# Pixel slots of 128 rows, and norm weights folded by diagonal matmuls, in a vision-transformer token projection

**Profile.** The page is one execution under the profiler, slowest core; times in us unless marked ns, Lnnn a source line. Parts: engine busy times, 40 slices in busy tenths (PEclk is TensorE's granted clock), DMA queues, the critical chain, the costliest instruction groups (busy, mean ns, idle before and its releaser), DMA issues.

```text
span 215.8 us, 4795 instructions
## 1 busy us (share of the span) xinstructions
PE 176.9 (82%) x1759; PEld 137.7 (64%) x1759; DVE 141.0 (65%) x566; ACT 67.3 (31%) x126; POOL 69.8 (32%) x76
## 2 busy tenths in 40 slices
PE   0016664999999999888899989899799999999970
PEld 0012224997999977676688978797665555665660
DVE  0569995656555989999999866778223565555340
ACT  0007813401455434664445362641001310111100
POOL 4000940032100255656754212028200344333441
PEclk9999575899999999999999999999999999999997
DMA  5999998000799890000002960001260211210120
GB/s 131 245 238 255 271 233 265 13 2 0 192 299 244 342 434 39 2 3 6 0 3 73 214 153 0 3 2 50 70 181 24 58 48 43 57 37 20 40 55 18
DMA packets 8203, 23.52 MB, mean 109 GB/s; under 512 B 2978, under 2 KB 5741, under 8 KB 7765
## 3 DMA queue, kind: packets, MB, share of 16 engines
q1 hardware_dynamic: 7190, 21.21, 36.6%
q0 software_dynamic: 992, 2.02, 3.6%
HBM read 20.31 MB, written 2.91 MB: 108 GB/s over the span
## 4 chain that ended last, share of the span: by engine, by line
PE 57%; DVE 23%; DMA 8%; issue 5%; POOL 4%; SPq 1%; ACT 1%; POOLq 1%; DVEq 0%
PE ps L681 10%; PE ps L493 9%; PE ps L463 7%; PE ps L704 6%; DVE region_tokenizer L786 6%; DMA region_tokenizer<-xk_dram 5%; PE ps L575 5%; DVE work L895 4%; PE ps L525 3%; POOL xg_scratch L1351 3%; PE ps L506 3%; PE ps L693 3%; DVE work L884 2%; PE ps L724 2%; PE ps L516 2%
## 5 line engine op out<-in xcount | busy, mean ns | idle before, releaser
L681 PE MATMUL ps<-region_experts,work 96*64 (+1 forms) x64 | 22.4, 492 | 0.1
L683 PE MATMUL ps<-second_up_w,work 96*64 96x384 f32 (+1 forms) x64 | 22.4, 492 | 0.0
L1260 ACT ACTIVATE work<-ps 128x768 f32<-128x768 f32 x8 | 6.5, 812 | 48.8 <-PE ps L683 48.8
L463 PE MATMUL ps<-region_tokenizer 120*128 120x192 f32 (+1 forms) x80 | 16.1, 360 | 5.0 <-DVE region_tokenizer L786 5.0
L463 PEld LDWEIGHTS ps<-region_tokenizer 120*128 120x128 f32 (+1 forms) x80 | 14.3, 202 | 6.3 <-issue 6.0
L704 PE MATMUL ps<-region_experts,work 128*64 x96 | 17.0, 329 | 0.5 <-DVE work L1095 0.5
L706 PE MATMUL ps<-second_down_w,work 128*64 128x192 f32 x96 | 17.1, 329 | 0.0
L1360 POOL DMA_INDIRECT work<-acc_scratch,row_i x8 | 10.4, 1297 | 17.6 <-DMA out_dram<-work 15.5
L895 DVE MATCH_REPLACE8 work<-work 128x36 f32<-128x36 f32 x96 | 15.9, 176 | 0.0
L1368 POOL DMA_INDIRECT out_dram<-work,row_i x8 | 7.9, 990 | 23.8 <-DVE work L1104 21.2
L506 PE MATMUL ps<-cst,pblk 128*72 128x128 f32 x96 | 12.0, 274 | 4.4 <-POOL pblk L1321 4.4
(11 more groups left out here) (168 smaller groups left out, 446.2 us busy)
## 6 DMA issues: line engine op xcount, KB each, us to landing
region_experts<-w_dram SPq DMA_DIRECT2D x2, 2304.0 KB
region_experts<-w_dram SPq DMA_DIRECT2D x1, 4608.0 KB, 26.5
region_tokenizer<-pk_dram SPq DMA_DIRECT2D x5, 576.0 KB, 16.3
region_tokenizer<-xk_dram SPq DMA_DIRECT2D x4, 540.0 KB, 7.9
wq_s<-wqkv_dram SPq DMA_DIRECT2D x1, 1728.0 KB, 22.4
xg_scratch<-work SPq DMA_DIRECT2D x2, 388.0 KB
work<-xg_scratch SPq DMA_DIRECT2D x8, 96.0 KB, 2.0
wo_s<-wout_dram SPq DMA_DIRECT2D x1, 576.0 KB, 21.1
```

What stands on the lines that cost most here:

```text
L463: mm = nc.tensor.matmul(ps[0:rows(t), PROJ_BANK[t], 0:D], xc[0:ROWS, s, t * P:t * P + rows(t)], weff[0:ROWS, s, :], start=(s == 0), stop=( ...
L681: nc.tensor.matmul(ps[0:GS, c, 0:384], xT[par][0:n, k, 0:GS], w[0:n, bass.ds(e, 1), cols], start=(k == 0), stop=(k == 1))
L683: mm = nc.tensor.matmul(ps[GS:P, c, 0:384], xT[par][0:n, k, GS:P], wb1[par][0:n, k, cols], start=(k == 0), stop=(k == 1))
```

**Timings so far.**

- time, median of three: 217.36 us
- span of the profiled execution: 215.8 us
- PE busy: 176.9 us (82%)
- DVE (vector engine) busy: 141.0 us (65%)
- ACT (ScalarE) busy: 67.3 us (31%)
- POOL (GpSimd) busy: 69.8 us (32%)
- last pixels summed (DVE L766 ends): 15.1 us
- first norm-bias matmul (PE L425): 17.41 us
- vector engine's fold (DVE L786): 21.50 to 35.3 us
- first projection tile (PE L463) starts: 35.43 us

**Computes.**

```python
shifts = ((1, -1, 0, 0), (-1, 1, 0, 0), (0, 0, 1, -1), (0, 0, -1, 1))
xc = concatenate([x] + [_shift2d(x, s) for s in shifts], axis=1)
...
t = t.transpose(0, 2, 4, 3, 5, 1).reshape(B, h * w, p * p * C5)
mu = mean(t, axis=-1, keepdims=True)
var = mean(square(t - mu), axis=-1, keepdims=True)
tn = (t - mu) * rsqrt(var + 1e-05) * ln_weight + ln_bias
return einsum('bnk,dk->bnd', tn, proj_weight) + proj_bias
...
h = h + attention(layernorm(h))
h = h + experts(layernorm(h))
```

**Patch.** The 768 pixels lie in 6 slots of 128 rows; the 192 edge pixels in a slot of 128 and one of 64 rows. For each shift and slot a diagonal matrix of norm weights is made (12 on ScalarE, 18 on GpSimd), and TensorE multiplies it by the projection weights and sums over the five shifts in PSUM; the vector engine copies the sums out. The edge weights are scaled on ScalarE. The sums of squares come behind the first tile, the bias and the variance behind the second. Squares take the place of the pixels, and the norm vectors come inside the table of constants, whose first part is loaded ahead of the pixels.

```diff
-PROJ_BANK = (4, 5, 6, 1, 4)
-HN_BANK = (7, 0, 7, 5, 6)
+ACT_DIAGS = 2
+PROJ_BANK = (0, 4, 5, 1, 0)
+HN_BANK = (7, 6, 7, 5, 6)
+SLOT_ORDER = (6, 7, 0, 1, 2, 3, 4, 5)
...
         @block.sync
-            sp.dma_start(cst[:, first], consts[:, first]).then_inc(count_in, 16)
-            for i in range(4):
-                sp.dma_start(xs[0:ROWS, 2 * i:2 * i + 2], xk[:, 2 * i:2 * i + 2]).then_inc(x_in[i], 16)
-            sp.dma_start(lnw_s[0:ROWS], lnw).then_inc(lnw_in, 16)
-            sp.dma_start(lnb_s[0:ROWS], lnb).then_inc(lnw_in, 16)
+            sp.dma_start(cst[:, 0:EARLY_W], consts[:, 0:EARLY_W]).then_inc(early_in, 16)
+            for i in range(3):
+                sp.dma_start(xs[:, 2 * i:2 * i + 2], xk[:, 2 * i:2 * i + 2]).then_inc(x_in[i], 16)
+            sp.dma_start(xs[:, PS], xk[:, PS]).then_inc(x_in[3], 16)
+            sp.dma_start(xs[0:TOP, PS + 1], xh).then_inc(x_in[4], 16)
             for f in range(SHIFTS):
-                sp.dma_start(pw[0:PIX, f], pk[:, f]).then_inc(pw_in[f], 16)
+                sp.dma_start(pw[:, f], pk[:, f]).then_inc(pw_in[f], 16)
...
         @block.tensor
+            def fold_shift(f):
+
+                pe.wait_ge(pw_in[f], 16)
+                if f < ACT_DIAGS:
+                    pe.wait_ge(diag_act, (f + 1) * PS)
+                else:
+                    pe.wait_ge(diag_pool, f - ACT_DIAGS + 1)
+                for s in range(PS):
+                    mm = nc.tensor.matmul(ps[:, 3 + s // 2, s % 2 * D:(s % 2 + 1) * D], diags[:, f, s, :],
+                                          pw[:, f, s, :], start=(f == 0 and s % 2 == 0),
+                                          stop=(f == SHIFTS - 1), skip_group_check=True)
+                    if f == SHIFTS - 1 and s % 2 == 1:
+                        mm.then_inc(fold_mm, 1)
+            early = const("lnb")
             for f in range(SHIFTS):
+                fold_shift(f)
+                if f < SHIFTS - 1:
+                    for s in range(PS):
+                        bias_part(f * PS + s, early[:, f * PS + s:f * PS + s + 1], pw[:, f, s, :], P)
...
+            def squares(half_):
+                pe.wait_ge(sq_done, 2 * half_ + 2)
                 for s in range(XL):
                     o = 32 * (s % 4)
-                    mm = nc.tensor.matmul(ps[o:o + 32, 2, 0:D],
...
-            pe.wait_ge(xc_done, 2)
-            pe.wait_ge(fold, SHIFTS - 1)
...
             for t in range(TT):
+                if t == 0:
+                    pe.wait_ge(xc_done, 2)
+                    pe.wait_ge(edge_w, 2)
...
-                for s in range(XL):
-                    if s == POOL_SLOTS:
-                        pe.wait_ge(fold_pool, 2 * (SHIFTS - 1))
-                    if s == XL - 3 and t >= 2:
+                for i, s in enumerate(SLOT_ORDER):
+                    if t == 0 and s % 2 == 0 and s < PS:
+                        pe.wait_ge(fold_ev, s // 2 + 1)
+                    if i == XL - 3 and t >= 2:
...
                         transposes(t - 2, t - 1, HN_BANK[t - 2])
...
                 mm.then_inc(proj_mm, 1)
                 if t == 0:
+                    squares(0)
+                    squares(1)
+                if t == 1:
 
                     pe.wait_ge(small_in, 16 * 7)
                     pe.wait_ge(bias4_ev, 1)
...
         @block.vector
-            dve.wait_ge(first_w, XL)
-            for f in range(1, SHIFTS):
-                dve.wait_ge(pw_in[f], 16)
-                if f > 1:
-                    dve.wait_ge(fold, f - 1)
-                for s in range(POOL_SLOTS):
-                    c = f * XL + s
-                    ins = nc.vector.scalar_tensor_tensor(
-                        out=weff[0:PIX, s, :], in0=pw[0:PIX, f, s, :], scalar=lnw_s[0:PIX, c:c + 1],
-                        in1=weff[0:PIX, s, :], op0=ALU.mult, op1=ALU.add)
-                ins.then_inc(fold, 1)
+            for i in range(PS // 2):
+                dve.wait_ge(fold_mm, i + 1)
+                nc.vector.tensor_copy(weff[:, 2 * i:2 * i + 2, :],
+                                      ps[:, 3 + i, 0:2 * D].rearrange("p (s d) -> p s d", s=2))\
+                    .then_inc(fold_ev, 1)
             dve.wait_ge(small_in, 16 * 7)
...
         @block.scalar
-            act.wait_ge(lnw_in, 32)
-            act.wait_ge(pw_in[0], 16)
-            act.wait_ge(ph_in, 16)
-            for s in range(XL):
-                nc.scalar.activation(weff[0:ROWS, s, :], pw[0:ROWS, 0, s, :], ACT.Copy,
-                                           scale=lnw_s[0:ROWS, s:s + 1]).then_inc(first_w, 1)
-            act.wait_ge(xc_done, 2)
-            for s in range(XL):
-                nc.scalar.activation(sq[0:ROWS, s, :], xc[0:ROWS, s, :], ACT.Square).then_inc(sq_done, 1)
+            act.wait_ge(early_in, 16)
+            for f in range(ACT_DIAGS):
+                for s in range(PS):
+                    nc.scalar.activation(diags[:, f, s, :], const("ident"), ACT.Copy,
+                                         scale=const("lnw")[:, f * PS + s:f * PS + s + 1]).then_inc(diag_act, 1)
...
             act.wait_ge(bias4_mm, 1)
             nc.scalar.activation(bias4[:, :], ps[:, 2, 0:D], ACT.Copy).then_inc(bias4_ev, 1)
-            act.wait_ge(sq4_mm, 1)
+            act.wait_ge(sq4_mm, 2)
             nc.scalar.activation(sqsum.rearrange("p o (a n) -> p (o a) n", a=2), ps[:, 6:8, 0:288], ACT.Copy)\
                 .then_inc(sqsum_done, 1)
...
         @block.gpsimd
+            pool.wait_ge(early_in, 16)
+            for f in range(ACT_DIAGS, SHIFTS):
+                lnw = const("lnw")[:, f * PS:(f + 1) * PS]
+                nc.gpsimd.tensor_tensor(out=diags[:, f], in0=const("ident").unsqueeze(1).broadcast_to([P, PS, P]),
+                                        in1=lnw.unsqueeze(2).broadcast_to([P, PS, P]), op=ALU.mult)\
+                    .then_inc(diag_pool, 1)
...
-            pool.wait_ge(first_w, XL)
-            for f in range(1, SHIFTS):
-                pool.wait_ge(pw_in[f], 16)
...
```

More of the change, by code:

```diff
@@ L18 @@
 DH = D // 2
+PIXELS = C * PATCH * PATCH
+PS = PIXELS // 128
+EDGE = 4 * C * PATCH
 XL = 8
-PIX = C * PATCH * 2
-HALO = 4 * C * PATCH // XL
-ROWS = PIX + HALO
+TOP = EDGE - 128
 SHIFTS = 5
@@ L61, in rows, with depth @@
     return min(P, TOK - t * P)
+def depth(s):
+    return TOP if s == XL - 1 else P
 CONST = {}
 _at = 0
-for _n, _w in (("ident", P), ("upper", P), ("diag", N), ("diag_out", N), ("tri", 64), ("iota", EXP),
-               ("steps", 8 * STEPS), ("group", 2 * TILES), ("spare", TT), ("token", TT), ("count", XL)):
+for _n, _w in (("ident", P), ("count", XL), ("lnw", SHIFTS * PS + 2), ("lnb", SHIFTS * PS + 2), ("upper", P), ("diag", N), ("diag_out", N), ("tri", 64), ("iota", EXP),
+               ("steps", 8 * STEPS), ("group", 2 * TILES), ("spare", TT), ("token", TT)):
     CONST[_n] = (_at, _at + _w)
@@ L71, with constants @@
 CONST_W = _at
-def constants():
+EARLY_W = CONST["upper"][0]
+def constants(lnw, lnb):
     t = np.zeros((P, CONST_W), np.float32)
@@ L98, in constants, with build @@
     cnt[:, :-1, :] += 1
-    col("count")[:PIX] = cnt.reshape(PIX, XL)
-    col("count")[PIX:ROWS] = 1
+    col("count")[:, :PS] = cnt.reshape(P, PS)
+    col("count")[:, PS:] = 1
+    col("lnw")[:] = lnw
+    col("lnb")[:] = lnb
     return t
-def build(nc, xk, pk, ph, lnw, lnb, pb, wqkv, scale, wout, bout, ws, bs, w1, b1, w2, b2, b1c, consts, out):
+def build(nc, xk, xh, pk, ph, ph2, pb, wqkv, scale, wout, bout, ws, bs, w1, b1, w2, b2, b1c, consts, out):
     fp32 = mybir.dt.float32
@@ L142, in build @@
         xc = take(XL * TOK, "p (s n) -> p s n", s=XL)
-        pw = take(SHIFTS * XL * D, "p (f s d) -> p f s d", f=SHIFTS, s=XL)
+        pw = take(SHIFTS * PS * D, "p (f s d) -> p f s d", f=SHIFTS, s=PS)
+        pedge = take(2 * D, "p (s d) -> p s d", s=2)
+        diags = take(SHIFTS * PS * P, "p (f s n) -> p f s n", f=SHIFTS, s=PS)
         weff = take(XL * D, "p (s d) -> p s d", s=XL)
-        sq = take(XL * TOK, "p (s n) -> p s n", s=XL)
+        sq = xs
         xsum = take(TOK, "p (a n) -> p a n", a=1)
@@ L287, in build @@
         ps = ctx.enter_context(nc.psum_tensor("ps", [P, 8, 512], fp32))
-        x_in = [sem(f"x_in{i}") for i in range(4)]
-        lnw_in, cst_in, count_in, ph_in, wq_in, wo_in, small_in = (sem(f"{n}_in") for n in (
-            "lnw", "cst", "count", "halo_w", "wqkv", "wout", "small"))
+        x_in = [sem(f"x_in{i}") for i in range(5)]
+        cst_in, early_in, ph_in, wq_in, wo_in, small_in = (sem(f"{n}_in") for n in (
+            "cst", "early", "halo_w", "wqkv", "wout", "small"))
         pw_in = [sem(f"pw_in{f}") for f in range(SHIFTS)]
@@ L298, in build @@
             "mean_mm", "centred", "squared", "var_mm", "bias_mm", "bias_ev"))
-        fold, fold_pool, first_w, var_ev, rs_done, proj_mm = (sem(n) for n in (
-            "folded", "folded_pool", "fold_first", "var_ev", "rstd_done", "proj_mm"))
+        fold_mm, fold_ev, diag_act, diag_pool, edge_w, var_ev, rs_done, proj_mm = (sem(n) for n in (
```

(160 more changed lines are left out.)

22 lines of the change are left out of this document (3 added, 19 removed).

**Forecast.** The prediction took the tokenizer's second path, from QKV weights through ScalarE's copy to the transposes, as the bound: 1.3 us later plus 1.2 us of half clock, 2.5 us slower, giving 219.9 us, range 217.0 to 222.3 us.

**Outcome.** The edit cost 4.3% of the run time.

| | before | after |
|---|---|---|
| time, median | 217.36 us | 227.22 us (225.93 to 227.75) |
| ratio after to before | | 1.043, 95% interval 1.039 to 1.047 |
| span of the profiled execution | 215.8 us | 224.1 us |
| first projection tile starts | 35.43 us | 31.11 us |
| first transposes of normed rows start | 46.80 us | 49.06 us |

Some executions of a kernel are slower as a whole (of the kernel before 221.90 and 222.05 us, beside two of 217.36), and the ratios leave them out.

A forecast was written before the change was run, and what follows sets the result against it.

The forecast's parts named there:

- a second path: Tokenizer: QKV weights land at 36.1 us, ScalarE copies, vector engine subtracts until 42.24 us; transposes at 46.80 us hang on it.
- the first projection tile would start at 31.0 us: TensorE in the tokenizer: 10.4 us of fold products and 3.4 us of bias products from about 17.2 us.
- the QKV copy would start at 37.4 us: ScalarE evicts the squares first, about 0.7 us, so the copy starts at 37.4 instead of 36.1 us.
- Two terms: Ahead of the QKV copy: first tile (16 x 0.172) ends at 33.8 us, squares (3.1 us or less) at about 36.7.
- half clock behind TensorE's wait would cost 1.2 us: Before the transposes TensorE idles about 4.5 us; half clock over about 4 us costs up to 2 us, counted 1.2.
- the sum: Whole kernel: 1.3 us for the later second path plus 1.2 us for half clock, 2.5 us slower.
- The other side: Tokenizer: QKV weights land a microsecond earlier, clock stays at 2.4 GHz, squares end before 35 us; time then 216.3 us.

The follow-up runs named there:

- the trace with 1.49 us: Against the changed kernel, QKV copy ahead of the squares' eviction and bias and variance products behind the first tile; this profiled execution 222.64 us, median of ten 221.86 us.

**Why the prediction was wrong.**

The prediction had the direction and the path right and the size wrong: 2.5 us slower, 219.9 us with 222.3 as the upper end, against 227.22 us measured. The main cause of the measured outcome is this: ScalarE's copy of the QKV weights stands behind the eviction of the squares, so the normed rows come 2.26 us later (transposes at 49.06 instead of 46.80 us), TensorE waits 2.96 us for them, and its clock is at half through that wait and for 8.7 us behind it, which makes the same projection and transposes take 4.15 us longer. With the copy moved ahead of the squares and the variance formed one tile earlier, the wait was gone, the clock was 1.00 up to the first Q and K products, and these began at 54.21 us where the kernel before had 54.35; of 4.3% the five fastest of ten executions kept 1.0%, and the median of all ten 1.9%.

**That the freed vector engine would bring nothing, because a second path ends at the same moment: right.** The first tile began 4.3 us earlier and the transposes 2.26 us later. When the variance alone was formed earlier, the transposes did not move: 17.95 us behind the first tile's start in both kernels.

**That the first projection tile would start at 31.0 us: right in the number, in part by luck.** It started at 31.11. But the fold on TensorE was to begin at 17.2 us and take 13.8; it began at 15.50 and took 15.6, and the two errors cancelled.

**That the QKV copy would start at 37.4 us, 1.3 us later: right in kind, 2.25 us in fact.** Two terms were too small. The first tile was priced at 2.75 us, but the 64-row slot costs a pause of 0.23 us on either side, and it took 3.19; the squares, with the same slot, took 3.4 us and not 3.1 or less. The Trainium skill, "TensorEngine Tiling (Array Packing)", Key Properties, says that "Changing tiling mode (not just tile) drains the TensorE". This trace agrees: 0.23 us idle ahead of the 64-row load and 0.23 us behind it. The prediction also let the QKV weights land at 36.1 us as before; they landed at 27.9, so that the copy had 10 us of nothing but its place in the list to wait for, behind the squares in whose memory it writes. That did not change the end of the path, but it made the delay avoidable.

**That half clock behind TensorE's wait would cost 1.2 us, at most 2: this is the step that failed.** The prediction took the length from the kernel before, where about 4 us of work ran at half clock behind a wait of 4.9 us. The half clock came, with a wait of 2.96 us where 4.5 were expected, and lasted twice as long behind it: 8.7 us, in another trace of the same kernel 8.5, and 9.2 with the variance products made 96 columns wide. Measured on the stretch from the transposes to the first Q and K products: 12.19 us in the changed kernel, 8.04 us when five products without use stood in part of the wait and the clock was 1.00. That is 4.15 us where 1.2 was counted; the time fell to 222.7 us, from 227.2 in the first measurement of the changed kernel and 226.3 in the second, and 0.9 us of that is a pause in the attention which that kernel does not have. The Trainium skill, "TensorE: Matmul & The Clock Gate", section "HAM oscillation — how this bites in real kernels", describes such a case: TensorE waits for its next data and starts the next tile at half rate, each time. The trace with wide variance products agrees, with 1.00 ahead of a wait of 3.67 us and 0.50 behind it; but with the variance alone formed earlier a wait of 2.37 us passed at 1.00, so here it was not each time. In both traces of the changed kernel itself the clock had fallen some 2 us before the wait, so the wait did not start the half clock there. What started it, and why it lasted over 8 us here and 4 us in the kernel before, was not settled.

**What the sum did not hold.** At full clock the stretch behind the transposes takes 8.04 us against 7.55 before, 0.49 us more; that the pauses at the 64-row slots make this up was not tried by itself. One pause of TensorE in the attention, 0.90 us, is new. Together: 2.26 + 4.15 + 0.49 + 0.90 is 7.8 of the 8.3 us by which the span grew; the rest, 0.5 us, was not followed.

**The other side.** The strongest way to a faster kernel was an earlier QKV load, squares done before 35 us, and the clock kept at 2.4 GHz. The load did come earlier, by 8 us. The squares ended at 37.8, and the copy could not use it; the clock was not kept either.

**What to carry to other kernels.**

Work taken off an engine is worth what the next path at the same point allows; follow that path to its last step, and look at what stands ahead of it in an in-order list, even when its data has long been there. When a change leaves TensorE done early in front of a wait, price the work behind the wait both ways, at full and at half clock for all of it: here it was 8.04 us or about 12.2, and the traces differed in which they got. Memory that is used twice sets an order: here the squares lay where the copy had to write, so the copy could not simply be moved.

**What the runs showed of the hardware.**

Loads into 128 rows ran faster than loads into 120 or 96. In the kernel before, pixels (120 rows) and projection weights (96 rows) came at 240 to 254 GB/s between 5 and 25 us. In the changed kernel (128 rows) it was 359 and 380 GB/s in the windows from 5 to 15 us; from 20 to 25 us, when the QKV weights (96 rows) were loading, it was 228. The pixels and projection weights that stand ahead of the QKV weights are the same number of bytes in both kernels (2160, 2880 and 144 KB), so the rate is the likely reason why the QKV weights landed 8 us earlier. The number of rows, the row length and the order of the loads all differ; none was tried by itself.

The mean granted clock does not tell what half clock costs: it is 0.963 in the profiled execution of the kernel before and 0.964 in that of the changed one. In the kernel before the clock was at half from 22.3 to 29.2 and from 32.6 to 39.4 us, but until 35.4 us the vector engine's fold set the time, so only some 4 us of that fell on work that counted. In the changed kernel it was at half from 44.2 to 57.8 us, just as long, and 8.7 us of that did.

The pause in the attention group stands after the 40th of 48 like instructions in the changed kernel and four of its variants, and is 0.40 (twice), 0.90, 1.49 and 1.83 us long; in the second trace of the changed kernel the group takes 0.97 instead of 0.65 us. In the kernel before, and in the one with ten more TensorE instructions ahead of it, that group runs through. It falls in a stretch in which the expert weights load (DMA share 0.85 to 1.05 from 71.8 to 79.0 us in the trace with 1.49 us). A cause was not shown.
